# Gathered rows in their final place, wider PSUM rings and a later product with W1 in a two-layer graph kernel

**Profiler page.** The page is one execution under the profiler, slowest core; times in us unless marked ns, Lnnn a source line. Parts: engine busy times, 40 slices in busy tenths (PEclk is TensorE's granted clock), DMA queues, the critical chain, the costliest instruction groups (busy, mean ns, idle before and its releaser), DMA issues.

```text
span 1037.8 us, 14313 instructions
## 1 busy us (share of the span) xinstructions
PE 662.7 (64%) x3271; PEld 452.1 (44%) x3271; DVE 757.6 (73%) x3537; ACT 703.8 (68%) x2048; POOL 765.3 (74%) x807
## 2 busy tenths in 40 slices
PE   0458777777787778878755665765657555565540
PEld 0346555555555556655544555655533111111110
DVE  4889999999898798988776766766556755555540
ACT  3659998999898898988715534544466865556550
POOL 7777777777777777777367777777756777777777
PEclk9989999999899898989959877777856988767665
DMA  7676786687976776764448789788645634444421
GB/s 202 194 208 189 226 279 204 219 273 247 297 221 197 234 237 212 242 209 163 153 122 285 257 273 278 251 268 271 221 155 155 211 121 140 134 138 139 132 96 35
DMA packets 89104, 209.87 MB, mean 202 GB/s; under 512 B 20602, under 2 KB 22793, under 8 KB 89008
## 3 DMA queue, kind: packets, MB, share of 16 engines
q1 hardware_dynamic: 63802, 161.20, 48.6%
q0 software_dynamic: 25216, 47.76, 15.6%
HBM read 122.85 MB, written 90.07 MB: 205 GB/s over the span
## 4 chain that ended last, share of the span: by engine, by line
POOL 32%; issue 12%; DMA 6%; PE 5%; DVE 4%; ACT 3%; SPq 0%; DVEq 0%; POOLq 0%
POOL out_dram L524 17%; POOL xs L518 12%; DMA xs<-x_all,row_tab 4%; POOL h_res L518 3%; DVE match L1152 1%; DMA x1d_in<-x_all 1%; ACT yb L801 1%; PE psum L754 1%; PE psum L661 1%; ACT src_b L952 1%; DMA src_b<-src_t 1%; PE psum L776 1%; PE psum L662 1%; PE psum L748 0%; DVE dots L1448 0%
## 5 line engine op out<-in xcount | busy, mean ns | idle before, releaser
L524 POOL DMA_INDIRECT out_dram<-yb,at_last x196 | 195.0, 995 | 71.2 <-issue 58.2
L518 POOL DMA_INDIRECT xs<-x_all,row_tab x196 | 186.9, 953 | 63.6 <-issue 55.8
L518 POOL DMA_INDIRECT xs<-in_x,src_tab x196 | 188.4, 961 | 60.9 <-issue 59.1
L518 POOL DMA_INDIRECT h_res<-in_x,dst_tab x196 | 187.8, 958 | 59.7 <-issue 59.7
L801 ACT ACTIVATE h_res<-node_in,shift,rstd 128x128 f32<-128x128 f32 (+1 forms) x392 | 155.9, 484 | 0.3 <-DVE shift L1284 0.3
L1477 DVE SCALAR_TENSOR_TENSOR src_b<-src_b,same_prev 128x128 f32<-128x128 f32 x196 | 69.2, 353 | 89.7 <-ACT src_b L952 79.3
L801 ACT ACTIVATE yb<-psum,shift,rstd 128x128 f32<-128x128 f32 x198 | 74.5, 456 | 84.1 <-DMA out_dram<-yb,at_last 80.5
L961 ACT ACTIVATE xsT<-psum 128x512 f32<-128x512 f32 x48 | 28.7, 597 | 140.8 <-PE psum L754 140.6
L776 PE MATMUL psum<-src_b,ident_inv 128*128 128x512 f32 x90 | 68.6, 854 | 86.1 <-DVE src_b L1477 86.1
L754 PE MATMUL psum<-ident,xs 128*128 128x128 f32 x192 | 41.7, 357 | 68.5 <-DMA xs<-x_all,row_tab 68.5
L606 PE MATMUL psum<-h_res 128*128 128x512 f32 x98 | 58.9, 685 | 40.1 <-ACT h_res L808 39.9
(11 more groups left out here) (312 smaller groups left out, 1761.4 us busy)
## 6 DMA issues: line engine op xcount, KB each, us to landing
x1d_in<-x_all SPq DMA_DIRECT2D x98, 256.0 KB, 4.1
node_in<-in_x SPq DMA_DIRECT2D x48, 512.0 KB, 4.2
x_all<-h_res SPq DMA_DIRECT2D x48, 512.0 KB
out_dram<-node_out SPq DMA_DIRECT2D x48, 512.0 KB, 3.8
x_all<-yb SPq DMA_DIRECT2D x49, 256.0 KB
src_b<-src_t SPq DMA_DIRECT2D x49, 256.0 KB, 6.7
agg_rows<-src_b SPq DMA_DIRECT2D x49, 256.0 KB, 3.3
node_in<-x_all SPq DMA_DIRECT2D x24, 512.0 KB, 5.8
```

The lines of the kernel that those rows point to most:

```text
L518: return pool.indirect_dma_start(out=to, out_offset=None, in_=table, in_offset=bass.IndirectOffsetOnAxis(ap=idx, axis=0))
L524: return pool.indirect_dma_start(out=table, out_offset=bass.IndirectOffsetOnAxis(ap=idx, axis=0), in_=rows, in_offset=None, bounds_check=l ...
```

**Timings so far.**

| | before |
|---|---|
| median of 3 runs | 1039.67 us (1039.25 to 1042.54) |
| the profiled execution's own time | 1039.52 us |
| its span in the trace | 1037.8 us |
| busy share of the span: PE, PEld, DVE, ACT, POOL | 64%, 44%, 73%, 68%, 74% |
| granted TensorE clock, mean | 0.835 |
| first gather of stage two starts | 521.05 us |
| last gather of stage two starts | 766.25 us |
| first scatter of stage three starts | 776.56 us |

**Reference program.**

```python
x = layernorm(x + attention_layer(x, edge_attr, ...))   # first layer: x1
h = x @ W                                               # second layer
s1, s2 = h @ a1, h @ a2
e = leaky_relu(s1[src] + s2[dst], 0.2)
attention = softmax(e)                                  # over all edges
msgs = attention[:, None] * h[src]
out = segment_sum(msgs, dst, num_segments=N)
x = layernorm(x + out)
```

**Modification.** The gathers of stage two write straight into `h_res`, at the place of the product that will replace them (rows of 128 floats at a distance of 129), and `xs` isn't used there any more; a gather waits for its own ring of semaphores instead of for the turn. Look-ups alternate between two bank pairs (0 and 1, 6 and 7). Banks 2 to 5 hold in turn a group's turned rows and then its product. The score column becomes a matmul of its own with one column, written beside a look-up and copied into `h_res` by VectorE. The product follows the turn by two steps, not one. The logits of `lead` are computed inside VectorE's loop. Waits for the last stores of x1 and for the late node loads are added.

```diff
+        def x1_tile(i):
+            return h_res[:, i * DH:i * DH + D]
+        def look_up(r):
+            lo = 3072 if r >= LEAD and (r - LEAD) % 2 == 0 else 0
+            return psum[:, lo:lo + 1024].rearrange("p (t w) -> p t w", t=G)
+        def source_cols(g):
+            return look_up(g + 2 + LEAD)[:, :, ROW + 1:ROW + 2]
+        def row_bank(g):
+            return bank[2 + g % 4]
+        def nodes_landed(eng):
+            for k in range(GROUPS - NX, GROUPS):
+                eng.wait_ge(x1_stored[k % NX], landed(k, NX))
...
                 if s == GROUPS:
-                    for u in range(NX):
-                        pass
+                    nodes_landed(sp)
...
+            nodes_landed(pool)
             pool.wait_ge(fix_stored, 16)
             for g in range(GROUPS):
                 pool.wait_ge(row_done, g + 1)
-                wait(pool, x1_T, g - XS + 1)
+                if g >= XS:
+                    pool.wait_ge(got_x1[g % XS], use(g - XS, XS) * 16 * G)
                 for t, idx in enumerate(columns(row_tab, g)):
-                    gather(tile(xs[:, g % XS, :], t), x1_all, idx)\
+                    gather(x1_tile(g * G + t), x1_all, idx)\
...
+            def look_up_free(r):
+                if r == LEAD:
+                    pe.wait_ge(fix_act, FIX_ROWS)
+                wait(pe, row_done, r if r < LEAD else r - 1)
             def rows_of(r):
-                wait(pe, row_done, r)
+                look_up_free(r)
...
-            for s in range(GROUPS):
-                g = s - 1
+            for s in range(GROUPS + 1):
+                g = s - 2
                 if edge(g):
                     pe.wait_ge(x1_turned, g + 1)
-                    pair = 2048 + (g % 2) * 1024
+                    look_up_free(s + LEAD)
                     for t in range(G):
-                        last = mm(psum[:, pair + t * 256:pair + t * 256 + DH], tile(xsT[:, g % 2, :], t), w1[:, :],
-                                  start=True, stop=True)
-                    last.then_inc(h_mm, 1)
+                        last = mm(source_cols(g)[:, t, :], tile(xsT[:, g % 2, :], t), w1[:, D:DH], start=True, stop=True)
+                        rows = mm(tile(row_bank(g), t), tile(xsT[:, g % 2, :], t), w1[:, 0:D], start=True, stop=True)
+                    rows.then_inc(h_mm, 1)
+                    if s + LEAD >= GROUPS:
+                        last.then_inc(rows_mm, 1)
                 if s < END:
                     pe.wait_ge(got_x1[s % XS], use(s, XS) * 16 * G)
+                    wait(pe, h_kept, s - 3)
                     for t in range(G):
-                        last = tr(bank[2 + s % 2][:, t * P:(t + 1) * P], tile(xs[:, s % XS, :], t), ident[:, :])
+                        last = tr(tile(row_bank(s), t), x1_tile(s * G + t), ident[:, :])
                     last.then_inc(x1_T, 1)
                 if s + LEAD < GROUPS:
                     rows_of(s + LEAD)
...
-            for s in range(GROUPS):
-                g = s - 1
+            for s in range(GROUPS + 1):
+                g = s - 2
                 if s < END:
                     act.wait_ge(x1_T, s + 1)
-                    fn(xsT[:, s % 2, :], bank[2 + s % 2], ACT.Copy).then_inc(x1_turned, 1)
+                    fn(xsT[:, s % 2, :], row_bank(s), ACT.Copy).then_inc(x1_turned, 1)
                 if edge(g):
                     act.wait_ge(h_mm, g + 1)
...
+                    rows = h_res[:, g * G * DH:(g + 1) * G * DH].rearrange("p (t d) -> p t d", t=G)
+                    fn(rows[:, :, 0:D], row_bank(g).rearrange("p (t d) -> p t d", t=G), ACT.Copy).then_inc(h_kept, 1)
...
+                        act.wait_ge(late_loaded[j % NI], use(j, NI) * 16)
...
-                if s == BASE + 1:
+                if s == BASE + 2:
                     act.wait_ge(min_col, 1)
...
             def rows_at(r):
                 dve.wait_ge(rows_mm, r + 1)
+                if edge(r + 2):
+                    reach_of(r + 2)
+                g = r - LEAD - 2
+                if g >= 0:
+                    kept = v.tensor_copy(s_src[:, g * G:(g + 1) * G], source_cols(g))
+                    if not edge(r):
+                        kept.then_inc(row_done, 1)
+                if not edge(r):
+                    return
+                pair = look_up(r)
...
-            for s in range(GROUPS):
-                dots_of(s)
-                if s + LEAD < GROUPS:
-                    rows_at(s + LEAD)
-                if s + LEAD + 2 < GROUPS:
-                    reach_of(s + LEAD + 2)
+            for s in range(GROUPS + 1):
+                if edge(s):
+                    dots_of(s)
+                rows_at(s + LEAD)
+                if s == BASE + 1:
+                    dve.wait_ge(row_done, s + LEAD + 1)
+                    logits(lead, lead_min).then_inc(min_col, 1)
...
             for t in range(G):
...
-                last = v.tensor_tensor_reduce(out=dots[:, t * D:(t + 1) * D], in0=tile(xs[:, END % XS, :], t),
+                last = v.tensor_tensor_reduce(out=dots[:, t * D:(t + 1) * D], in0=x1_tile(i),
...
-            dve.wait_ge(h_kept, END)
+            dve.wait_ge(row_done, GROUPS + 1 + LEAD)
             logits(tail, min_p[:, :]).then_inc(min_col, 1)
```

More of the change, by code:

```diff
@@ L653, in add_outputs @@
                 return last
+            def look_up_free(r):
+                if r == LEAD:
+                    pe.wait_ge(fix_act, FIX_ROWS)
+                wait(pe, row_done, r if r < LEAD else r - 1)
             def rows_of(r):
-                wait(pe, row_done, r)
+                look_up_free(r)
                 for t in range(G):
-                    to = psum[:, (t // 2) * 512 + (t % 2) * 256:(t // 2) * 512 + (t % 2) * 256 + ROW + 1]
+                    to = look_up(r)[:, t, 0:ROW + 1]
                     lhs = reach[:, r % 2, t * P:(t + 1) * P]
@@ L759, in _ @@
             pe.wait_ge(h_kept, END)
+            pe.wait_ge(row_done, GROUPS + 1 + LEAD)
             mm(bank[6][:, 0:P], ones[:, :], diag[:, :], start=True, stop=True)
@@ L778, in _ @@
                     for t in range(G):
-                        last = tr(bank[7][:, t * P:(t + 1) * P], tile(xs[:, END % XS, :], t), ident[:, :])
+                        last = tr(bank[7][:, t * P:(t + 1) * P], x1_tile(END * G + t), ident[:, :])
                     last
@@ L1137, in attr_count @@
                 return sum(16 * (2 + (j * EB * G < LASTROW)) for j in range(b % 2, b + 1, 2))
+            s_src = h_res[:, :].rearrange("p (t d) -> p t d", d=DH)[:, :, D]
             def per_head(a):
@@ L1148, in rows_at @@
                 dve.wait_ge(rows_mm, r + 1)
-                pair = psum[:, 0:1024].rearrange("p (t w) -> p t w", t=G)
+                if edge(r + 2):
[8 more added lines that the diff above has]
+                pair = look_up(r)
                 v.tensor_tensor(row_of[:, u, 0, :], pair[:, :, ROW], src_less[:, cols], ALU.add)
@@ L1441, in _, with logits @@
                 rows_at(r)
-                reach_of(r + 2)
+            def logits(cols, least):
+                c.link(v.tensor_tensor(logit[:, cols], s_src[:, cols], s_dst[:, cols], ALU.add))
+                c.link(v.scalar_tensor_tensor(logit2[:, cols], logit[:, cols], SLOPE, logit[:, cols], ALU.mult, ALU.max))
+                c.link(v.scalar_tensor_tensor(logit[:, cols], logit2[:, cols], -1.0, pen_pad[:, cols], ALU.mult, ALU.add))
+                return v.tensor_reduce(least, logit[:, cols.start:max(cols.stop, TILES + 1) if cols.start else cols.stop],
+                                       AX, ALU.min)
             def dots_of(g):
@@ L1521, in _ @@
             v.memset(agg[:, NA - 1, (G - 1) * D:G * D], 0.0)
-            dve.wait_ge(h_kept, BASE)
-            logits(lead, lead_min).then_inc(min_col, 1)
+            dve.wait_ge(dots_done, GROUPS)
             dve.wait_ge(got_x1[END % XS], use(END, XS) * 16 * G - 16)
```

**Outcome.** Change in run time: +1.4%.

| | before | after |
|---|---|---|
| median of runs | 1039.95 us (10 runs) | 1056.78 us (9 runs, 1046.93 to 1067.13) |
| ratio, 95% interval | | 1.0138 [1.0104, 1.0172] |
| the profiled execution, its span | 1039.52 us, 1037.8 us | 1069.02 us, 1067.3 us |
| first, last gather of stage two | 521.05, 766.25 us | 522.47, 778.10 us |
| first scatter of stage three | 776.56 us | 806.00 us |

The change made the kernel 1.4% slower. Its time scatters by 2%; the ratio is that of the means without the two slow runs above 1067 us, and the profile shows the longest execution of all, so the pieces read from it are larger than those of the median.

What follows compares the result with a forecast made beforehand. Stage two was taken as bound by POOL issuing gathers, their stretch unchanged; only the stage's end grows, by a second product after the last turn: 1039.7 + 2.2 = 1041.9 us, between 1038 and 1047.5.

Steps and rivals of the forecast that it cites:

- The wait that the change takes away costs nothing.: Stage two, POOL's gathers: the wait for an earlier group's turn is only 0.3 us issue gaps, so removing it gains nothing.
- With turn and look-up that still fits into the 5 us that a group's gathers take: Stage two, TensorE: the longer product, about 2.6 us, fits with turn and look-up beside 5 us of gathers; their stretch stays.
- A product of 2.6 us: TensorE in stage two: a group's product grows from about 1.5 us by 1.1 us for eight small matmuls.
- Some 2.2 us later: End of stage two: two products follow the last turn, moving the tail's exponential from 770.35 to about 772.5 us.
- The way to the faster side, a higher clock for a busier TensorE: Products and last turn run faster, leading logits leave the path; stage three starts 1 to 2 us earlier, near 1038; faster 0.11.
- The risk named last, that the fuller TensorE slows the look-ups until GpSimd waits: Stage two: fuller TensorE slows look-ups until POOL waits, giving a time beyond the forecast, range to 1047.5 us; slower 0.36.

**Why the prediction was wrong.**

The main cause: the change lengthened a loop beyond the pace of the gathers. VectorE's row numbers wait for a load of source numbers, TensorE's products and turns stand behind the row numbers, ScalarE scales node rows behind a turn, and SyncE sends the next source load only behind the store of those rows. A round takes 21.7 us for four groups in the profiled execution (18.5 us in a round of the kernel before), while GpSimd gathers four groups in 20.1 us. TensorE fell behind, the row numbers came late (12.1 us of waits on GpSimd), and four turned groups stood behind the last gather. Loosened at either of two places, with the products' work left as it was, the kernel took 1044.49 us (source loads sent two groups earlier) and 1043.47 us (VectorE's comparison behind the row numbers) against 1056.78 us.

- **The wait that the change takes away costs nothing.** This held. It is the wait of a gather for the turn of the group four back. The gathers were bound by their issue before, and from the first to the last they took 245.2 us before and 247.0 us in the changed kernel with the source loads sent two groups earlier: nothing was won.
- **"With turn and look-up that still fits into the 5 us that a group's gathers take", and so the stretch of gathers keeps its length.** This is the step that failed. It added up busy times and didn't follow the order. The diff puts a wait for VectorE's look-up (`look_up_free`) ahead of the product, the product ahead of the turn, and the comparison that waits for a source load ahead of the row numbers. With SyncE's order, in which a source load follows a node store, that puts two products and two turns into a round of the loop, where the kernel before had a look-up, one product and one turn. The stretch grew from 245.2 to 255.6 us. That the work does fit shows in the changed kernel with early source loads: its products are nearly as long (179.9 us of busy time against 184.7), its last gather starts at 766.72 us, and TensorE waits for gathers again.
- **A product of 2.6 us (1.5 us for the old product, 1.1 us for eight small matmuls).** It was mis-sized: it added means of busy time over stretches at both clock levels, while the stage ends at the lower one. The old kernel's last product alone took 2.09 us at a granted clock of 0.50, not 1.5. In the changed kernel the four instructions of a tile take 0.45 us where the granted clock is 1.00 and 0.85 us where it is 0.50, so a product takes 1.8 or 3.4 us. At the end of the stage it is 3.4 us, and turn and product together make the 4.27 us between two turns.
- **"Some 2.2 us later" for the tail's exponential, as two products follow the last turn and not one.** The term was real but too small. With the source loads sent two groups earlier, the time from the last gather to the first scatter is 14.1 us against 10.3 us before, 3.8 us more. With 3.4 us for a product in place of 2.6 the forecast's own sum puts the exponential at 774.1 us, and it started there at 774.77 us, behind a last gather 0.5 us later. Adding the one-column matmuls to the old kernel alone makes the time behind the last gather 15.3 us; leaving out three of four columns in the new kernel makes it 12.2 us, but at a higher clock too (0.63 from 762 to 775 us, against 0.50 with all columns). How the term divides between the one-column work and the second step between turn and product is not shown, as no run changed that step alone.
- **The way to the faster side, a higher clock for a busier TensorE.** It didn't come where it was needed, at the end of the stage. Here is the changed kernel by stretches (stretch, length, busy us of PE, PEld, DVE, ACT and POOL, then granted clock, DMA share, GB/s):

```profile
720.00:760.00 40.00, 29.66 (x224) 28.45 (x224) 26.16 (x171) 17.91 (x48) 29.50 (x32) 0.83 0.75 250
768.00:792.00 24.00, 24.00 (x116) 23.84 (x115) 9.07 (x65) 12.86 (x36) 8.50 (x9) 0.50 0.38 124
```

While it worked off the backlog TensorE was busy for 24.00 of 24 us, at 0.50, its lower level of 1.2 GHz.
- **The risk named last, that the fuller TensorE slows the look-ups until GpSimd waits.** This came closest, but the range ended at 1047.5 us, as if the loss could be a few microseconds only. A loop 8% too long over 48 groups, its backlog and the longer end of the stage cost 29 us in the profiled execution.

On the price of a one-column matmul, the Trainium skill's page "TensorE: Matmul & The Clock Gate", in the section on the back-to-back issue gap, says that the spacing in a stream of weight loads and matmuls is set by both. The trace agrees. A tile's product, a pair of instructions with 129 columns, held its place for 0.23 us at a granted clock of 1.00 and 0.44 us at 0.50 in the kernel before; with the one-column pair added it is 0.45 and 0.85 us. So the one-column pair takes about 0.22 and 0.41 us, nearly as long as the wide one, and the page of the profile shows as long a weight load for either:

```profile
L769 PEld LDWEIGHTS psum<-w,xsT 128*128 128x128 f32 x384 | 79.9, 258 | 65.9 <-issue 62.6
...
L770 PEld LDWEIGHTS psum<-w,xsT 128*128 128x128 f32 x384 | 79.4, 256 | 0.0
```

**What to carry to other kernels.**

Where a diff moves a wait ahead of other work on an engine, follow the new wait back through every queue until it ends or comes back to its start; if it comes back, compare one round of the loop with the time that the bounding engine takes for the same groups, at both clock levels. The loop may have been there before, with time to spare, as here. A total of waiting says little: in the changed kernel TensorE waited 61.7 us for row numbers and the gathers came late; with three of the four one-column matmuls left out it waited 76.4 us for them, the round fell to 20.2 us, and the gathers came on time. Here, sending one load of the loop two groups earlier gave back seven tenths of the loss.

**What was not expected of the hardware.**

- The granted clock stayed at 0.50 over 24 us in which TensorE was never idle, while in stage one of the same kernel (200 to 300 us) it was 0.98 with TensorE busy for 77% of the time. A busier TensorE didn't get the faster clock here; what decides it is left open, as no run was made for it. Nor was it tried why the changed kernel's time scatters more than that of the others; its two fastest executions (1046.93 and 1048.7 us) had a mean granted clock of 0.847 and 0.846, its three longest (1067.01 to 1069.02 us) 0.825 to 0.834.
- Gathers into rows 516 bytes apart took 958 ns of GpSimd each against 953 ns into rows 512 bytes apart, and with the source loads sent earlier the last one started within 0.5 us of the old one.
